# Decayed attention: q and k parts laid out rows first in DRAM, and scratch buffers overlaid so that weighted scores do not wait for stores

## The chip, the cores and the metric

The kernel runs as one launch on the 8 cores of one Trainium2 chip. Each core gets one of two batches and one quarter of its tokens to write out; nothing is exchanged between cores, so each computes the first attention of its batch for all 1024 tokens. The time is that of the slowest core in device microseconds, the median of three runs.

TensorE is PE in the rows (PEld its weight loads), VectorE DVE, ScalarE ACT, GpSimd POOL, SyncE SP. SPq and ACTq rows are transfers issued by SP and ACT.

## The reference, cut to what matters

The program is two transformer layers: attention with decayed scores, a routed feed-forward, a state space mixer, and routed experts. The change touches only the first of the four.

```python
def _L0_attn_ref(x, Wq, bq, Wk, bk, Wv, bv, Wo, bo, alpha):
    DT = 1.0
    N_HEAD = 16
    B, T, D = x.shape                      # 2, 1024, 128
    H = N_HEAD
    hd = D // H                            # 8
    scale = hd ** (-0.5)
    q = (x @ Wq.T + bq).reshape(B, T, H, hd)
    k = (x @ Wk.T + bk).reshape(B, T, H, hd)
    v = (x @ Wv.T + bv).reshape(B, T, H, hd)
    scores = jnp.einsum('bqhd,bkhd->bhqk', q, k) * scale
    idx = jnp.arange(T)
    lag = jnp.abs(idx[:, None] - idx[None, :]).astype(jnp.float32)
    decay = jnp.exp(-alpha * lag * DT)
    scores = scores * decay
    attn = jax.nn.softmax(scores, axis=-1)
    out = jnp.einsum('bhqk,bkhd->bqhd', attn, v).reshape(B, T, D)
    return out @ Wo.T + bo
```

## The kernel before, in words

A head has only 8 rows of queries and keys. To keep float32 accuracy with bf16 products, `head_projections` (L601) splits q and k into three bf16 parts, and a product of two split numbers is a stack of part pairs: 64 rows of contraction, in which query part a meets key parts 0 to 2 (or 0 and 1 for the last a). Building such a stack means repeating rows over partitions, and this goes by way of DRAM: the parts are stored once and loaded several times into other partitions.

There are two sets of parts. The **plain** ones (`t.plain`, DRAM tensors `q_parts` and `k_parts`) give scores with queries as rows; VectorE multiplies these by the decay and takes row maxima. The **folded** ones (`t.parts`, DRAM `q_folded` and `k_folded`) have the decay, which is exponential in the distance, multiplied into q and k, and give the same weighted scores with keys as rows, for blocks on one side of the diagonal.

The 16 heads go in four groups g of four, each group as two pairs e = 0, 1. `decayed_attention` (L766) runs over 128 units k (one head by 128 queries); a group has 32 units, a chunk c has 8 (four heads by 256 queries).

- TensorE: `scores(k)` (L928) two units ahead of VectorE. Ten units behind, `weights`: for the first two key blocks of a chunk `turn` transposes the weighted scores (L941), for the other six `across` (L973) multiplies folded parts. Two units further behind, `values` (L998). One program order, so a wait in one of these holds the others.
- VectorE: folding products (L1019 to L1034), then one weighting per unit (L1051). Chunks use two buffers `held` in turn.
- ScalarE: exponentials (L1062), two per unit.
- GpSimd: issues the first key loads, makes the folded third parts (L858), lowers scores by row maxima (L862), copies values (L903).

Stores: SP stores the plain parts of the first two pairs (`store_plain`, L694 and L696, part by part), then their folded parts (`store_folded`, L705 and L707); ACT stores the plain parts of the other six pairs; SP then their folded ones. `FOLDED_STORED` is the count at which the six folded stores of the first two pairs have landed, twice that means all twelve. Loads: `load_queries` (L725) and `load_folded` (L748, L750) on SP, with `load_folded` for g = 0, e = 1 on ACT; `load_keys` (L735, L736) on POOL for g = 0, on SP later. SP's and ACT's first `load_folded` wait for `FOLDED_STORED`.

SBUF is a single arena. `t.prod` (folding products), `t.parts` and `t.plain` lie one behind the other over `t.qf`, `held[1]`, the second q and k buffer and `t.probsT`. Hence, in front of VectorE's unit 8 (the first that writes `held[1]`), in front of ScalarE's exponentials, and in front of SP's loads for g = 1, a wait for all stores:

```python
                if k == CHUNK:
                    dve.wait_ge(m.folded_stored, 2 * FOLDED_STORED)
```

Of the kernel before, what the change touches and what calls it, by code (L numbers as in the profile page):

```python
# [109 lines left out]
def build(nc, att_in, ffn_in, mix_in, exp_in, row_in, x_in, out):  # L110
# [4 lines left out]
    with ctx:  # L115
# [394 lines left out]
def attention_tiles(m):  # L510
# [15 lines left out]
    held = [None, None]  # L526
    held[0] = take(2 * HELD).rearrange("p (i c) -> p i c", i=2)
    first = take(3 * T).bitcast(BF16)
    t.kf_pairs = take(2 * 4 * SIDE)
    t.kf = t.kf_pairs.bitcast(BF16).rearrange("p (u q c) -> p u q c", u=2, q=2)  # L530
    t.vstat = take(2 * QB * HG * 32).rearrange("p (u k h c) -> p u k h c", u=2, k=QB, h=HG)
# [6 lines left out]
    temps = at  # L538
    t.qf = take(2 * 2 * SIDE).bitcast(BF16).rearrange("p (u q s t) -> p u q s t", u=2, q=2, s=2)
    held[1] = take(2 * HELD).rearrange("p (i c) -> p i c", i=2)  # L540
    second = take(3 * T).bitcast(BF16)
    t.held = held
    (q0, k0), (q1, k1) = both_halves(first), both_halves(second)
    t.q, t.k = [q0, q1], [k0, k1]
    t.probsT = take(PROBS * HG * 2 * P).rearrange("p (u e q t) -> p u e q t", u=PROBS, e=2, q=2)
    t.prod = ar[:, temps:temps + 6 * SIDE].rearrange("p (x t) -> p x t", x=3)
    temps += 6 * SIDE
    t.parts = ar[:, temps:temps + 3 * NPART * SIDE].bitcast(BF16).rearrange("p (a x t) -> p a x t", a=NPART, x=3)
    temps += 3 * NPART * SIDE
    t.plain = ar[:, temps:temps + NPART * T].bitcast(BF16).rearrange("p (i a t) -> p i a t", i=2, a=NPART)  # L550
    assert max(at, temps + NPART * T) <= ar.shape[1], (at, temps + NPART * T)
# [49 lines left out]
def head_projections(m, hC, mod):  # L601
# [4 lines left out]
    s_q, s_k, s_v = m.sem("q_summed"), m.sem("k_summed"), m.sem("v_summed")  # L606
    s_first, s_second, s_third = m.sem("part1_ready"), m.sem("part2_ready"), m.sem("part3_ready")
    s_rest, s_full, s_turned, s_bias = m.sem("rest_ready"), m.sem("qk_full"), m.sem("bias_turned"), m.sem("bias_ready")
# [8 lines left out]
    with nc.Block() as block:  # L617
        @block.tensor
        def _(pe):
            nc.tensor.matmul(turned, t.by_row[:, 0], m.att[:, bq:bq + 2], start=True, stop=True).then_inc(s_turned, 1)  # L620
# [34 lines left out]
        def _(dve):  # L655
# [12 lines left out]
            dve.wait_ge(s_turned, 1)  # L668
# [8 lines left out]
            for s in range(NSUP):  # L677
                dve.wait_ge(s_v, s + 1)
# [11 lines left out]
def store_plain(m, queue, t, a, pairs, stored):  # L690
# [3 lines left out]
    queue.dma_start(m.q_parts[pairs, a].rearrange("x d q t -> x (d q) t"), t.plain[rows, 0, a, :]).then_inc(stored, 16)  # L694
    for s in range(NSUP):
        queue.dma_start(m.k_parts[pairs, s, a].rearrange("x d q t -> x (d q) t"),  # L696
                        t.plain[rows, 1, a, s * SUP:(s + 1) * SUP]).then_inc(stored, 16)


def store_folded(m, queue, t, x, a, pairs):  # L700
# [3 lines left out]
    if x == 0:  # L704
        queue.dma_start(m.q_folded[pairs, a].rearrange("x d q t -> x (d q) t"), t.parts[rows, a, 0]).then_inc(m.folded_stored, 16)  # L705
    else:
        queue.dma_start(m.k_folded[pairs, a].rearrange("x d q t -> x (d q) t"),  # L707
# [4 lines left out]
PLAIN_QUERIES, PLAIN_KEYS = 16 * 2 * NPART, 16 * 2 * 2  # L712
# [4 lines left out]
def load_queries(m, sp, t, g, e, loaded, parts=range(NPART)):  # L717


    for a in parts:  # L720
        n = NPART if a < NPART - 1 else NPART - 1
        src = m.q_parts[2 * g + e, a].rearrange("d q t -> d (q t)").unsqueeze(0).broadcast_to([n, HD, 2 * T])
        for s in range(2):
            at = KT * s + a * NPART * HD
            sp.dma_start(t.q[g % 2][at:at + n * HD, e, :, :].rearrange("p q t -> p (q t)"), src).then_inc(loaded[e], 16)  # L725


def load_keys(m, sp, t, g, e, loaded):

    third = (NPART - 1) * NPART * HD  # L730
    for s in range(2):
        k = m.k_parts[2 * g + e, s].rearrange("a d q t -> (a d) (q t)")
        at = KT * s
        out = t.k[g % 2][:, e, :, :].rearrange("p q t -> p (q t)")
        sp.dma_start(out[at:at + third], k.unsqueeze(0).broadcast_to([NPART - 1, NPART * HD, 2 * SUP])).then_inc(loaded[e], 16)  # L735
        sp.dma_start(out[at + third:at + STACK], k[0:(NPART - 1) * HD]).then_inc(loaded[e], 16)  # L736


def load_folded(m, sp, t, g, e):


    q, k = (parts[2 * g + e].rearrange("a d q t -> a d (q t)") for parts in (m.q_folded, m.k_folded))
    keys = k.rearrange("a d c -> (a d) c")
    at = KT * e + LINE
    for a in range(NPART):
        n = NPART - a
        rows = slice(at, at + n * HD)
        sp.dma_start(t.qf[rows, g % 2].rearrange("p q s t -> p (q s t)"),  # L748
                     q[a].unsqueeze(0).broadcast_to([n, HD, 4 * SIDE])).then_inc(m.folded_loaded[e], 16)
# [1793 lines left out]
```

## Time and profile before

| | us |
|---|---|
| median of 3 runs | 669.05 (667.39 to 670.76) |
| the profiled execution, as timed | 669.29 |
| its span on the slowest core, core 6 | 667.5 |
| spans of the 8 cores | 661.3 to 667.5 |

Busy shares of the span on core 6: PE 70%, DVE 63%, ACT 56%, POOL 37%. The medians of the two dies are 664.9 and 664.8 us at a clock of 0.796 and 0.795. All positions below are us from the start of the span of core 6. Busy time is a sum over stages; an idle stretch is read from a stage's own rows, and the rows also name what ended it.

### The profile page before, as it was taken

The page shows a single profiled execution, that of the slowest core. Times are in us where ns is not written, and L with a number is a line of the kernel's source. Part 1 is how long each engine was busy: PE and PEld are TensorE (multiplying, and loading weights), DVE is VectorE, ACT ScalarE, POOL GpSimd, SP SyncE. Part 2 cuts the span into 40 slices and gives each one's busy share as a digit, 9 for nine tenths or more (in the row PEclk, how much of TensorE's full clock was granted, in tenths as well). Part 3 has the DMA queues.
Part 4 walks back from the last instruction along what each step waited for, and adds up shares of the span by engine and source line. Part 5 has one row for each costly group of instructions (what it writes and reads, how often), then busy time and mean ns, then how long its engine had stood idle before and what let it go on. Part 6 is the DMA issues. An engine that isn't in the chain of part 4 may idle for free. (4 is left out here: it accounts for less than half of the span.)

```text
span 667.5 us, 8925 instructions; the slowest of 8 cores (661.3 to 667.5 us)
## 1 busy us (share of the span) xinstructions
PE 468.4 (70%) x2952; PEld 233.0 (35%) x2952; DVE 417.2 (63%) x850; ACT 371.1 (56%) x646; POOL 249.6 (37%) x390
## 2 busy tenths in 40 slices
PE   3603000699999999997549978996986537776698
PEld 2400000344434343434316655633543111111476
DVE  3685000688888888823654658455666989997432
ACT  4560000489989899895532323306736758775542
POOL 3456100366566665664001126000230248886100
PEclk9955555699999999998558996995995855555599
DMA  8122153151332410000000000000007000000000
GB/s 258 64 87 101 46 121 136 58 107 66 86 87 72 102 46 1 2 1 1 0 0 1 0 0 1 1 0 0 1 0 289 1 0 0 1 0 0 1 0 9
DMA packets 7350, 29.20 MB, mean 44 GB/s; under 512 B 1896, under 2 KB 2792, under 8 KB 6536
## 3 DMA queue, kind: packets, MB, share of 16 engines
q1 hardware_dynamic: 5281, 26.04, 12.7%
q10 hardware_dynamic: 1063, 2.06, 1.3%
q0 software_dynamic: 960, 0.53, 0.3%
q8 instruction: 24, 0.39, 0.2%
q14 instruction: 22, 0.18, 0.1%
HBM read 23.38 MB, written 5.24 MB: 43 GB/s over the span
## 5 line engine op out<-in xcount | busy, mean ns | idle before, releaser
L1051 DVE CUSTOM_DVE_ANT_0 attention_arena<-bank,attention_arena 128x1024 f32<-128x1024 f32 x128 | 149.8, 1222 | 87.0 <-DMA k_folded<-attention_arena 53.5
L1062 ACT ACTIVATE attention_arena<-bank 128x512 f32<-128x512 f32 x256 | 139.3, 596 | 89.4 <-PE bank L941 80.5
L862 POOL TENSOR_TENSOR attention_arena<-attention_arena 128x256 f32<-128x256 f32 x128 | 77.1, 613 | 116.1 <-DVE attention_arena L1051 115.4
L928 PE MATMUL bank<-attention_arena 64*128 64x512 bf16 x256 | 51.8, 404 | 90.0 <-DVE attention_arena L1051 58.3
L998 PE MATMUL bank<-attention_arena 128*32 128x256 f32 x1024 | 81.6, 391 | 0.5 <-ACT raw L1078 0.3
L928 PEld LDWEIGHTS bank<-attention_arena 64*128 64x128 bf16 x256 | 12.5, 95 | 101.6 <-DVE attention_arena L1051 65.2
L2266 POOL TENSOR_TENSOR mixer_arena<-mixer_arena 128x1024 f32<-128x1024 f32 x16 | 37.5, 2347 | 21.1 <-ACT mixer_arena L2209 21.1
L973 PE MATMUL bank<-attention_arena 51*128 51x256 bf16 x384 | 37.8, 275 | 4.7 <-POOL attention_arena L894 2.6
L2220 ACT ACTIVATE bank<-mixer_arena 128x1024 f32<-128x1024 f32 x32 | 35.7, 1115 | 8.3 <-DVE mixer_arena L2250 8.3
L2182 PE MATMUL bank<-mixer_arena,ident 128*128 128x512 f32 x32 | 33.2, 1141 | 8.1 <-POOL mixer_arena L2275 8.0
L1800 POOL TENSOR_TENSOR scaled_low<-ffn_tile,scaled_high 128x512 fp32r<-128x512 f32 x8 | 10.3, 1290 | 75.8 <-ACT scaled_high L1861 75.8
L941 PE MATMUL bank<-ident,attention_arena 128*128 128x128 f32 x256 | 36.7, 289 | 0.0
L2173 PE MATMUL bank<-mixer_arena,sel_n 96*128 96x512 bf16 x32 | 16.5, 620 | 24.7 <-DVE mixer_arena L2232 13.6
L941 PEld LDWEIGHTS bank<-ident,attention_arena 128*128 128x128 f32 x256 | 28.8, 146 | 13.2 <-ACT attention_arena L1062 12.8
L998 PEld LDWEIGHTS bank<-attention_arena 128*32 128x32 f32 x1024 | 20.3, 108 | 37.5 <-ACT attention_arena L1062 24.9
L2244 DVE CUSTOM_DVE_ANT_0 mixer_arena<-bank,mixer_arena 128x768 f32<-128x768 f32 x32 | 29.4, 955 | 2.5 <-POOL mixer_arena L2266 0.2
L973 PEld LDWEIGHTS bank<-attention_arena 51*128 51x128 bf16 x384 | 11.2, 94 | 46.3 <-ACT attention_arena L1062 39.3
L1584 ACT ACTIVATE scaled_n_high<-ffn_tile 128x512 fp32r<-128x512 f32 x16 | 10.1, 632 | 28.5 <-DVE ffn_tile L1556 28.5
L1125 POOL TENSOR_TENSOR w_low<-ffn_tile,w_high 128x1024 fp32r<-128x1024 f32 x2 | 4.8, 2400 | 53.0 <-ACT w_high L1118 53.0
L1556 DVE TENSOR_TENSOR ffn_tile<-ffn_n,bank 128x512 f32<-128x512 f32 x16 | 10.9, 688 | 19.7 <-PE bank L1475 19.7
L2443 ACT ACTIVATE ex_tmp<-bank,late 128x256 f32<-128x256 f32 x36 | 15.1, 469 | 14.6 <-PE bank L2399 14.4
L2209 ACT ACTIVATE mixer_arena<-bank 128x1024 f32<-128x1024 f32 x16 | 16.4, 1023 | 10.9 <-PE bank L2173 10.9
(369 smaller groups left out, 1007.3 us busy)
## 6 DMA issues: line engine op xcount, KB each, us to landing
late<-exp_w SPq DMA_DIRECT2D x1, 4694.5 KB, 16.3
ffn_tile<-ffn_w SPq DMA_DIRECT2D x1, 3072.0 KB, 17.7
attention_arena<-q_parts SPq DMA_DIRECT2D x32, 96.0 KB
attention_arena<-k_folded SPq DMA_DIRECT2D x7, 288.0 KB
k_folded<-attention_arena SPq DMA_DIRECT2D x3, 576.0 KB
attention_arena<-k_folded SPq DMA_DIRECT2D x7, 192.0 KB
attention_arena<-k_parts SPq DMA_DIRECT2D x12, 96.0 KB
att_tile<-att_w SPq DMA_DIRECT2D x1, 1037.0 KB, 8.2
```

The lines of the kernel that those rows point to most:

```text
L862: nc.gpsimd.tensor_tensor(own(k), own(k), t.rowmax[:, k % 32:k % 32 + 1].broadcast_to([P, 2 * P]), ALU.subtract).then_inc(z.lowered, 1)
L928: mm = nc.tensor.matmul(score[k % 2][:, h * SUP:(h + 1) * SUP], t.q[g % 2][rows, e, u % 2, i * P:(i + 1) * P], t.k[g % 2][rows, e, u % 2, ...
L941: mm = nc.tensor.transpose(tile[:, (2 * q + i) * P:(2 * q + i + 1) * P], own(k)[:, s * P:(s + 1) * P], m.ident[:, :])
L973: mm = nc.tensor.matmul(tiles[tile_of(b, e) % 3][:, q * 2 * P:(q + 1) * 2 * P], t.kf[rows, g % 2, q, keys:keys + P], t.qf[rows, g % 2, q, ...
L998: mm = nc.tensor.matmul(pv[32 * h:32 * (h + 1), :], t.vstat[:, g % 2, j, h, :], t.probsT[:, b % PROBS, h // 2, h % 2, :], start=(s == 0), ...
L1051: nc.vector.tensor_tensor_reduce(weighted(k), score[k % 2][:, :], t.decay[:, start:start + T], 1.0, NEG, ALU.mult, ALU.max, t.rowmax[:, k ...
L1062: nc.scalar.activation(t.probsT[:, b % PROBS, e].rearrange("p q t -> p (q t)"), tiles[tile_of(b, e) % 3], ACT.Exp).then_inc(z.emptied, 1)
L2173: mm = nc.tensor.matmul(psB[:, a:c], t.sel[:, n, :], t.stack[:, a:c], start=True, stop=True)
L2182: nc.tensor.matmul(y, m.ident[:, :], t.g_read[:, n % 2, :, :].rearrange("p h t -> p (h t)"), start=False, stop=n == DS - 1, skip_group_che ...
L2220: nc.scalar.activation(dA[h][:, :], t.span[:, h, :], ACT.Exp, scale=t.A[:, h * DS + n:h * DS + n + 1]).then_inc(z.decayed, 1)
L2244: nc.vector.tensor_tensor_reduce(g, dA[h][:, 0:LEAD], g, 1.0, 0.0, ALU.mult, ALU.add, t.carry[:, at:at + 1]).then_inc(z.folded, 1)
L2266: nc.gpsimd.tensor_tensor(t.g[:, n % GB, 1, :], t.Bs[:, n % BB, :], t.u[:, 1, :], ALU.mult).then_inc(z.pool_driven, 1)
```

## The change

Three things, all in the first attention.

1. The four DRAM tensors change their order of dimensions. Before, part comes ahead of row; now row (HD) comes ahead of part, and in `k_parts` the half of the tokens comes outermost. A store then names 16 or 48 rows outermost where it named 2 or 6 pairs. A load of a repeated query part names 8 rows outermost and the 2 or 3 copies inside; keys are loaded with six transfers per pair instead of four, with rows in the same new order, so that each row of the contraction still meets its partner.
2. The arena is rearranged: `prod` overlays only `held[1]`, `plain` only `qf`, `parts` only the second buffers `kf1`, `plain1` and `vstat1`; `probsT` is moved out from under all of them.
3. The waits follow: VectorE's unit 8 waits for the third folded part to be made instead of for all stores; ScalarE's exponentials wait for no store of their own; the first `load_folded` on SP and ACT also waits for the plain stores of the other pairs. The second `kf` and `vstat` buffers, cleared before at the start of `head_projections`, are cleared by POOL in front of unit 24, after all folded stores; the loads of folded parts for g = 1 wait for that.

```diff
-        m.q_parts = nc.dram_tensor("q_parts", [NH // 2, NPART, HD, 2, N], BF16).ap()
-        m.k_parts = nc.dram_tensor("k_parts", [NH // 2, 2, NPART, HD, 2, SUP], BF16).ap()
-        m.q_folded = nc.dram_tensor("q_folded", [NH // 2, NPART, HD, 2, 2 * SIDE], BF16).ap()
-        m.k_folded = nc.dram_tensor("k_folded", [NH // 2, NPART, HD, 2, 4 * SIDE], BF16).ap()
+        m.q_parts = nc.dram_tensor("q_parts", [NH // 2, HD, NPART, 2, N], BF16).ap()
+        m.k_parts = nc.dram_tensor("k_parts", [2, NH // 2, HD, NPART, 2, SUP], BF16).ap()
+        m.q_folded = nc.dram_tensor("q_folded", [NH // 2, HD, NPART, 2, 2 * SIDE], BF16).ap()
+        m.k_folded = nc.dram_tensor("k_folded", [NH // 2, HD, NPART, 2, 4 * SIDE], BF16).ap()
...
-            nc.gpsimd.memset(t.kf_pairs, TWO_ONES)
-            nc.gpsimd.memset(t.vstat[:, :, :, :, :], 0.0)
+            nc.gpsimd.memset(t.kf0_pairs, TWO_ONES)
+            nc.gpsimd.memset(t.vstat[0][:, :, :, :], 0.0)
...
-    queue.dma_start(m.q_parts[pairs, a].rearrange("x d q t -> x (d q) t"), t.plain[rows, 0, a, :]).then_inc(stored, 16)
+    queue.dma_start(m.q_parts[pairs, :, a].rearrange("x d q t -> (x d) q t"), t.plain[rows, 0, a, :]).then_inc(stored, 16)
...
+def repeated(parts, a, n):
+    return parts[:, a].rearrange("d q t -> d (q t)").unsqueeze(1).broadcast_to([HD, n, parts.shape[2] * parts.shape[3]])
+def several(parts, n):
+    return parts[:, 0:n].rearrange("d a q t -> d a (q t)")
...
             sp.wait_ge(m.folded_stored, FOLDED_STORED)
+            sp.wait_ge(m.rest_stored, NPART * PART_STORED)
             load_folded(m, sp, t, 0, 0)
...
+                if k == 24:
+                    pool.wait_ge(m.folded_stored, 2 * FOLDED_STORED)
+                    nc.gpsimd.memset(t.kf1_pairs, TWO_ONES)
+                    nc.gpsimd.memset(t.vstat[1][:, :, :, :], 0.0).then_inc(z.v_ready, 1)
+                    pool.wait_ge(z.v_ready, CLEARED)
...
                 if k == CHUNK:
-                    dve.wait_ge(m.folded_stored, 2 * FOLDED_STORED)
+                    dve.wait_ge(z.third3, 3)
...
             act.wait_ge(m.folded_stored, FOLDED_STORED)
+            act.wait_ge(m.rest_stored, NPART * PART_STORED)
             load_folded(m, nc.scalar, t, 0, 1)
-            act.wait_ge(m.rest_stored, NPART * PART_STORED)
-            act.wait_ge(m.folded_stored, 2 * FOLDED_STORED)
             for b in range(UNITS):
                 exps(b)
```

On SP, around the first loads of folded parts (`x d (q)` are the outer sizes of the DRAM side of a store). Before:

```order
L705 DMA q_folded<-attention_arena 2x16x1536 [waits att_third3]
L707 DMA k_folded<-attention_arena 2x16x3072 [waits att_third3]
L748 DMA attention_arena<-q_folded 24x1x3072 [waits folded_stored]
L750 DMA attention_arena<-k_folded 24x6144
L748 DMA attention_arena<-q_folded 16x1x3072
L750 DMA attention_arena<-k_folded 16x6144
L748 DMA attention_arena<-q_folded 8x3072
L750 DMA attention_arena<-k_folded 8x6144
L705 DMA q_folded<-attention_arena 6x16x1536
L707 DMA k_folded<-attention_arena 6x16x3072
```

And in the changed kernel:

```order
L715 DMA q_folded<-attention_arena 16x2x1536 [waits att_third3]
L717 DMA k_folded<-attention_arena 16x2x3072 [waits att_third3]
L767 DMA attention_arena<-q_folded 24x1x3072 [waits rest_stored,folded_stored]
L769 DMA attention_arena<-k_folded 24x6144
L767 DMA attention_arena<-q_folded 16x1x3072
L769 DMA attention_arena<-k_folded 16x1x6144
L767 DMA attention_arena<-q_folded 8x3072
L769 DMA attention_arena<-k_folded 8x6144
L715 DMA q_folded<-attention_arena 48x2x1536
L717 DMA k_folded<-attention_arena 48x2x3072
```

The order on the queue is the same; the outermost size of each store and one wait moved. On POOL, in front of unit 24 (the rows follow the four small steps on the maxima of chunk 2), before:

```order
L883 TENSOR_TENSOR attention_arena<-attention_arena 128x4 [waits pool_step]
L883 TENSOR_TENSOR attention_arena<-attention_arena 128x4
L862 TENSOR_TENSOR attention_arena<-attention_arena 128x256 [waits att_weighted] x6
L894 COPY attention_arena<-attention_arena 3x2x256 [waits att_emptied,att_lowered]
L894 COPY attention_arena<-attention_arena 3x2x256 [waits att_lines_spread]
```

And in the changed kernel:

```order
L905 TENSOR_TENSOR attention_arena<-attention_arena 128x4 [waits pool_step]
L905 TENSOR_TENSOR attention_arena<-attention_arena 128x4
L923 MEMSET attention_arena 128x3072 [waits folded_stored]
L924 MEMSET attention_arena 128x1024
L884 TENSOR_TENSOR attention_arena<-attention_arena 128x256 [waits att_weighted,att_v_ready]
L884 TENSOR_TENSOR attention_arena<-attention_arena 128x256 [waits att_weighted] x5
```

The wait for all folded stores, which stood on DVE and ACT, now stands here, with two clears behind it.

## Rows read from the trace of the kernel before

**Rows 1.** Stages: window, its length, busy us of PE, PEld, DVE, ACT, POOL, clock, DMA share, GB/s.
```profile
67.30:120.60 53.30, 0.51 (x2) 0.00 (x1) 0.00 (x0) 0.00 (x0) 2.14 (x10) 0.50 0.33 97
120.60:275.00 154.40, 150.00 (x1664) 66.17 (x1668) 129.93 (x221) 135.71 (x256) 94.56 (x243) 0.97 0.26 67
```
**Rows 2.** Waits: who waited for whom: us in total, times, longest.
```profile
DVE attention_arena L1051 <- DMA k_folded<-attention_arena: 53.5, 1, 53.5
POOL attention_arena L735 <- DMA k_parts<-attention_arena: 15.4, 1, 15.4
```
**Rows 3.** Timeline up to the stall: start, us, engine, line, operation.
```profile
46.01 10.23 POOL L858 TENSOR_TENSOR attention_arena<-attention_arena 128x1536 bf16<-128x1536 f32 x3 [1.93 <-ACT attention_arena L1092]
...
47.78 1.35 ACTq L694 DMA_DIRECT2D q_parts<-attention_arena  x1
...
50.59 0.25 DVE L1038 RECIPROCAL rowg<-rowg 128x16 f32<-128x16 f32 x1
...
56.27 2.13 SPq L707 DMA_DIRECT2D k_folded<-attention_arena  x1
...
59.42 1.04 PE L928 MATMUL bank<-attention_arena 64*128 64x512 bf16 x4 [6.70 <-DMA attention_arena<-q_parts]
```
**Rows 4.** The stall, its end, and the first folded product in the timeline.
```profile
81.39 0.72 SPq L748 DMA_DIRECT2D attention_arena<-q_folded  x1
...
85.43 0.27 ACTq L750 DMA_DIRECT2D attention_arena<-k_folded  x1
...
98.56 0.78 SPq L707 DMA_DIRECT2D k_folded<-attention_arena  x1
120.62 1.23 DVE L1051 CUSTOM_DVE_ANT_0 attention_arena<-bank,attention_arena 128x1024 f32<-128x1024 f32 x1 [53.48 <-DMA k_folded<-attention_arena]
120.66 4.28 SPq L725 DMA_DIRECT2D attention_arena<-q_parts  x6
...
121.77 1.22 DVE L1051 CUSTOM_DVE_ANT_0 attention_arena<-bank,attention_arena 128x1024 f32<-128x1024 f32 x1
...
121.91 0.61 PE L928 MATMUL bank<-attention_arena 64*128 64x512 bf16 x2 [54.10 <-DVE attention_arena L1051]
...
128.76 0.56 PE L973 MATMUL bank<-attention_arena 51*128 51x256 bf16 x4
```
**Rows 5.** Transfers by stretch: window, its length, clock, busy share of 16 DMA engines, GB/s.
```profile
60.00:80.00 20.00, 0.50 0.15 58
...
96.00:112.00 16.00, 0.50 0.38 155
...
139.00:147.00 8.00, 1.00 0.81 135
```
**Rows 6.** The same for the us in which the clock rises.
```profile
129.00:130.00 1.00, 0.94 0.21 66
```
**Rows 7.** A transfer of the page's last part: KB, us from issue to landing.
```profile
out_channels<-xC SPq DMA_DIRECT2D x1, 128.0 KB, 1.7
```
**Rows 8.** Timeline of SP's issues for group 1 and later, and unit 32.
```profile
136.98 1.09 SPq L748 DMA_DIRECT2D attention_arena<-q_folded  x1
...
153.28 4.19 SPq L725 DMA_DIRECT2D attention_arena<-q_parts  x6
...
163.72 3.58 SPq L736 DMA_DIRECT2D attention_arena<-k_parts  x1
...
197.80 4.18 SPq L725 DMA_DIRECT2D attention_arena<-q_parts  x6
```
**Rows 9.** VectorE's weighting of unit 32, in the timeline.
```profile
154.58 1.22 DVE L1051 CUSTOM_DVE_ANT_0 attention_arena<-bank,attention_arena 128x1024 f32<-128x1024 f32 x1
```
**Rows 10.** POOL's lowering, of the page's groups: busy us, mean ns | idle before, releaser.
```profile
L862 POOL TENSOR_TENSOR attention_arena<-attention_arena 128x256 f32<-128x256 f32 x128 | 77.1, 613 | 116.1 <-DVE attention_arena L1051 115.4
```
**Rows 11.** The two clears on POOL, in the timeline.
```profile
16.47 5.22 POOL L634 MEMSET attention_arena<- 128x6144 f32 x1 [4.98 <-POOLq L484]
21.62 2.08 POOL L635 MEMSET attention_arena<- 128x2048 f32 x1
```

More of the change, by code:

```diff
@@ L619, in _ @@
         def _(pe):
[L620 removed]
+            nc.tensor.matmul(turned, t.by_row[:, 0], m.att[:, bq:bq + 2], start=True, stop=True).then_inc(s_v, 1)
             for s in range(NSUP):
@@ L704, in store_folded @@
     if x == 0:
-        queue.dma_start(m.q_folded[pairs, a].rearrange("x d q t -> x (d q) t"), t.parts[rows, a, 0]).then_inc(m.folded_stored, 16)
+        queue.dma_start(m.q_folded[pairs, :, a].rearrange("x d q t -> (x d) q t"), t.parts[rows, a, 0]).then_inc(m.folded_stored, 16)
     else:
-        queue.dma_start(m.k_folded[pairs, a].rearrange("x d q t -> x (d q) t"),
+        queue.dma_start(m.k_folded[pairs, :, a].rearrange("x d q t -> (x d) q t"),
                         t.parts[rows, a, 1:3].rearrange("p x t -> p (x t)")).then_inc(m.folded_stored, 16)
@@ L720, in load_queries @@
+def load_queries(m, queue, t, g, e, loaded, parts=range(NPART)):
     for a in parts:
         n = NPART if a < NPART - 1 else NPART - 1
-        src = m.q_parts[2 * g + e, a].rearrange("d q t -> d (q t)").unsqueeze(0).broadcast_to([n, HD, 2 * T])
         for s in range(2):
             at = KT * s + a * NPART * HD
[L725 to L736, printed above, removed]
@@ L739, in load_folded, with load_keys @@
-def load_folded(m, sp, t, g, e):
-    q, k = (parts[2 * g + e].rearrange("a d q t -> a d (q t)") for parts in (m.q_folded, m.k_folded))
-    keys = k.rearrange("a d c -> (a d) c")
+            queue.dma_start(t.q[g % 2][at:at + n * HD, e, :, :].rearrange("p q t -> p (q t)"),
+                            repeated(m.q_parts[2 * g + e], a, n)).then_inc(loaded[e], 16)
+def load_keys(m, queue, t, g, e, loaded):
+    for a in range(NPART):
+        n = NPART if a < NPART - 1 else NPART - 1
+        for s in range(2):
+            at = KT * s + a * NPART * HD
+            queue.dma_start(t.k[g % 2][at:at + n * HD, e, :, :].rearrange("p q t -> p (q t)"),
+                            several(m.k_parts[s, 2 * g + e], n)).then_inc(loaded[e], 16)
@@ L744, in load_folded @@
+def load_folded(m, queue, t, g, e):
     at = KT * e + LINE
@@ L747, in load_folded @@
         rows = slice(at, at + n * HD)
-        sp.dma_start(t.qf[rows, g % 2].rearrange("p q s t -> p (q s t)"),
-                     q[a].unsqueeze(0).broadcast_to([n, HD, 4 * SIDE])).then_inc(m.folded_loaded[e], 16)
-        sp.dma_start(t.kf[rows, g % 2].rearrange("p q c -> p (q c)"), keys[0:n * HD]).then_inc(m.folded_loaded[e], 16)
+        queue.dma_start(t.qf[rows, g % 2].rearrange("p q s t -> p (q s t)"),
+                        repeated(m.q_folded[2 * g + e], a, n)).then_inc(m.folded_loaded[e], 16)
+        queue.dma_start(t.kf[g % 2][rows].rearrange("p q c -> p (q c)"),
+                        several(m.k_folded[2 * g + e], n)).then_inc(m.folded_loaded[e], 16)
         at += n * HD
@@ L843, in _ @@
                     sp.wait_ge(z.filled, 17 * 4 * (g - 1))
+                else:
+                    sp.wait_ge(z.v_ready, CLEARED)
                 for e in range(2):
```

65 lines of the change are left out of this document (34 added, 31 removed).

## The prediction, made before the changed kernel was run

> **What bounds the kernel now.** I read the stages first, then the waits, then the timeline around the longest wait, and last the transfers under it. The stages [rows 1] show one that does nothing: from 67.3 to 120.6 us TensorE is busy for 0.51 us, VectorE and ScalarE for none, POOL for 2.14. The stage behind it, the attention proper, keeps TensorE busy 150.0 of 154.4 us. The waits [rows 2] name what ended the gap: VectorE's weighting waited once, 53.5 us, for stores of `k_folded`.
>
> The timeline dates it. VectorE is free at 50.8 us [rows 3], but the scores of pair e = 1 come only at 59.4, when its queries have landed [rows 3]. Eight units later it stops; unit 8 starts at 120.62, when all folded stores are down [rows 4], although the last of them was issued at 98.56 [rows 4]. Behind it TensorE resumes at 121.91 and reaches its first folded product (`across`, unit 12 on its program) at 128.76 [rows 4]. That moment is my mark: from it on everything runs in one pipeline, so by as much as it comes earlier, the kernel ends earlier.
>
> Why are the stores slow? [rows 5] From 60 to 80 us the stores in flight end up being those whose outermost size is 2, and 0.15 of the 16 engines is busy, 2.4 of them, moving 58 GB/s. From 96 to 112 us there are only those with an outermost size of 6: 0.38 of 16 is 6.1, at 155 GB/s, so 25 GB/s for each. The share follows the outermost size of the DRAM side.
>
> By the Trainium skill, DMA: Bandwidth & Descriptors, section "Why a DMA increments its semaphore by 16 and not by 1", the number of engines is the largest up to 16 that divides the outermost sizes of both sides. The trace agrees, 2 and 6 engines against shares of 0.15 and 0.38.
>
> **The change, part by part.** I follow the chain to the mark, then to the next group.
>
> *The last folded store of the first pairs.* It waits for POOL's third part, 46.01 + 10.23 = 56.24 us, and is issued at 56.27 [rows 3]. POOL comes to that work after key loads, 12 now where it had 8; it begins them when the plain stores are down, 15.4 us of waiting now [rows 2], which on more engines ends some 2 us earlier, and pays 4 more issues. I cost the two at nothing together; the 1.93 us that POOL waited for ScalarE in front of L858 [rows 3] cover an error of that size. The store itself took until 81.39, when SP and ACT went on [rows 4]. With an outermost size of 16 it has 192 KB to move on 16 engines; the nearest row is a store of 128 KB over all rows, 1.7 us from issue to landing [rows 7]. With 0.7 us of issue and somewhat more data I take 3.0 us: 59.3. The plain stores of the other pairs, for which the loads now wait as well, are issued by ACT from 47.8 [rows 3] and in the same way should be down before 59; that new wait costs nothing unless ACT's nine issues drag, and up to 3 us if they do.
>
> *The folded loads of group 0.* 12 transfers: per pair 48 rows of 6 KB and 48 rows of 12 KB, 864 KB, for both 1728 KB or 1.77 MB. Nearest row: the same 12 transfers for group 1, which moved 135 GB/s from 139 to 147 us at a share of 0.81 [rows 5], having begun to be issued at 136.98 [rows 8], so 2 us or a little more before data flowed at that rate; I take 2.5. 1.77 MB at 135 GB/s are 13.1 us. They land at 59.3 + 2.5 + 13.1 = 74.9. Bounds: 8 engines (the new outermost size of the repeated loads) at 25 GB/s each [rows 5] give 200 GB/s, 8.9 us, 70.7. At the rate per busy engine of rows 5, 135 / (0.81 x 16) = 10.4 GB/s, 8 engines give 83 GB/s, 21.3 us, 83.1. I take the middle value because it is the same data to the same rows.
>
> *What else could be last at the mark.* VectorE no longer waits at unit 8; it may start at 50.9 and needs 1.15 us a unit (120.62 to 121.77 [rows 4]), so units 0 to 12 are done at 65.8. POOL can lower only after 56.2: eight units at 0.61 us [rows 10] and the steps on the maxima, about 64. ScalarE is free once its six loads are issued, which took from 81.39 to 85.70 [rows 4], so at 59.3 + 4.3 = 63.6. Transposes and the first exponentials take TensorE to about 67.3. So the mark cannot come before 67.3, and the loads at 74.9 are what comes last. Gain at the mark: 128.76 - 74.9 = 53.9 us.
>
> *The clock.* At the mark before, the clock was just rising, from 0.50 to 1.00 (1.2 and 2.4 GHz), since the us from 129 on has 0.94 [rows 6]: 7.1 us after TensorE had resumed [rows 4]. Now it waits up to 7.6 us directly in front of the mark, so the full pipeline starts at 1.2 GHz. If it stays there for 7.1 us again, TensorE, which is the busy engine of this stage, does about half the work of that time: a loss of 3.5 us at most, and none if the clock is already up. I take 2.3, since part of that time TensorE will have been waiting for its partners anyway.
>
> *The next group.* All folded stores must be down before SP loads group 1 and before POOL clears. 2.65 MB on 16 engines at 25 GB/s are 6.6 us, mixed with the loads; issued behind them, at 63.6 to 68, I put them down at 80 to 82. SP then issues 24 transfers of about 0.65 us, 15.7 us (20 took from 120.66 to 136.98 [rows 4, 8], 0.8 each with some in full queues; the six query loads in 4.28 [rows 4] are 0.71 each, and key loads are shorter): pair 0 lands at about 91, pair 1 at 100. Unit 32 was weighted at 154.58 [rows 9], 25.8 us after the mark, now 74.9 + 2.3 + 25.8 = 103.0. Slack 3 us or more. POOL's two clears cost half of 5.22 + 2.08 [rows 11], 3.7 us, on an engine that is busy 94.6 of 154.4 us [rows 1]; unit 24's lowering is wanted ten units later, 11 us or more. Nothing there, and 3.7 us at most if it is not caught up. Folded parts of group 1, issued behind these, land at about 110, wanted 12 units after unit 32, at 117. In later groups SP has 36 issues at 0.65 = 23 us inside the 44.5 us from one group's start to the next (153.28 to 197.80 [rows 8]). Nothing.
>
> *Sum.* -53.9 + 2.3 = -51.6 us. The profiled execution took 669.3, so 617.7; the median is only 0.2 lower. I say **617.5 us**.
>
> **A rule against the change.** The loads go into few partitions: 8, 16 or 24 rows each. Rows 5 show that when 0.81 of the engines are busy with them, they move 135 GB/s, less than 6 engines do with stores, 155. Something other than the number of engines holds them, so more engines don't help, and the first rival rests on that.
>
> The Trainium skill, SBUF — State Buffer, section "Door 1: The DMA port swizzle", says that four neighbouring partitions share a port and bandwidth goes by the ports that a transfer reaches; its figure of 27.2 GB/s a port would give an 8-row transfer 54 to 82 GB/s whatever the engines. By that rule alone, with the 24-, 16- and 8-row transfers one after another on each queue, I estimate the loads at some 8 to 16 us, around my middle value.
>
> **Rivals.** (1) *The folded loads are slow*, at 83 GB/s: landing 83.1, gain 45.7 - 2.3, **626 us**. For it: the low rate per busy engine. Against: the same bytes went at 135 with other splits. (2) *They are quick*, and other work bounds the mark at 67.3 to 70.7: gain 58 to 61.5 less 1 to 2, **610 us**. For it: they come from two queues into different partitions. (3) *The transfers do not spread*; only the overlay works. Then the stores land when they did, at 81.39 and 120.6, folded loads are in by about 100, but group 1's plain loads still start at 120.66 and pair 1 of it, issued until 136.98 [rows 8], lands at 139; the first unit on it, unit 34, came two weightings after unit 32 [rows 9], at 156.9, so the gain is 17.9 us: **651 us**. For it: only an inference from shares ties the engines to the outermost size. (4) *Slower*: issuing. Issues of k loads took up to 3.58 us when queues were full [rows 8], and there are now 36 of them per group. If every one took more than 44.5 / 36 = 1.24 us, each group would be bounded by SP; the gain of 51.6 over three groups is gone from 61.7 / 36 = 1.7 us. At 2 us it costs 3 x 27.5 = 82 us: **700 us**. Against: short issues are 0.6 to 0.7, the long ones stood behind transfers on 2 engines. (5) *Group 1 comes late*, stores down at 90: pair 1 lands at 108 for 103 + 2, 4 more, **622 us**.
>
> **How the numbers follow.** Forecast 0.58, rival 1 0.13, rival 2 0.14, rival 3 0.06, rival 4 0.03, rival 5 0.06. The range reaches from rival 2's lower end, 606, to rival 1 with the clock's and the clears' bounds, 632; it leaves out 0.09 and some tail. A difference of 0.5%, 3.3 us, is about what a measurement can tell from none: faster 0.96, within 0.01, slower 0.03.
>
> **What would show it.** DVE's wait on `k_folded` gone; between 57 and 60 us SP's first `load_folded`; TensorE's first `across` between 71 and 83, ended by a landing of `q_folded` or `k_folded` loads; clock 0.5 until some us after; a share over 0.8 while the last six folded stores run; no wait on `k_parts` at unit 32; POOL's clears with no TensorE wait behind them; everything after 275 us as before, moved. I would be wrong if the stores still took over 10 us or the group starts waited for loads.

## The result, and the profile after

The changed kernel takes 619.36 us in the median (618.9 to 647.26, 4 runs), the kernel before beside it 669.39. The ratio is 0.9252, 95% interval 0.9222 to 0.9283. I said 617.5 us in 606 to 632. In some executions, with any of the kernels, several cores run at a lower clock behind the attention and need 368 to 373 us there for 362 to 365, so the ratios and the medians further down leave out those in which this slowed a whole die, and a few us are read from the two moments that follow.

For the parts of the change I use two moments that every core shows: its first value product, about 1 us behind the first folded product of my mark, and its last. The row of the line of the value products gives both, at the end, on the slowest core of each kernel (count, ns of one, first start to last). The kernel before, core 6:

```profile
L998 PE MATMUL bank<-attention_arena x1024: 377/379/404, 129.5 to 302.8; 128*32 128x256 f32 x171
```

After, core 4, as all rows of after below:

```profile
L1025 PE MATMUL bank<-attention_arena x1024: 377/403/635, 77.9 to 252.8; 128*32 128x256 f32 x171
```

The first comes 51.6 us earlier, the attention is 1.6 us longer (174.9 for 173.3), and the rest as long as before (364.3 for 364.7). In the mean of the eight cores: 127.1 to 75.3, and 173.3 to 174.7.

The waits after, which answer to [rows 2]:

```profile
DVE attention_arena L1078 <- PE bank L955: 35.4, 38, 7.5
...
POOL attention_arena L756 <- DMA k_parts<-attention_arena: 16.2, 1, 16.2
...
PE bank L955 <- DMA attention_arena<-k_parts: 13.7, 1, 13.7
...
PE bank L1000 <- DMA attention_arena<-k_folded: 7.7, 1, 7.7
```

The wait of 53.5 us for stores is gone. What waits for transfers now is TensorE: 13.7 us for the first plain keys, 7.7 at the mark. The timeline, which answers to [rows 3, 4]:

```profile
37.93 6.65 POOL L756 DMA_DIRECT2D attention_arena<-k_parts  x12 [16.18 <-DMA k_parts<-attention_arena]
...
47.43 10.23 POOL L880 TENSOR_TENSOR attention_arena<-attention_arena 128x1536 bf16<-128x1536 f32 x3 [2.85 <-ACT attention_arena L1119]
...
57.68 0.53 SPq L717 DMA_DIRECT2D k_folded<-attention_arena  x1
...
60.32 0.70 SPq L767 DMA_DIRECT2D attention_arena<-q_folded  x1
...
68.84 0.39 PE L955 MATMUL bank<-attention_arena 64*128 64x512 bf16 x2
76.89 0.61 PE L1000 MATMUL bank<-attention_arena 51*128 51x256 bf16 x4 [7.66 <-DMA attention_arena<-k_folded]
...
82.49 4.24 SPq L746 DMA_DIRECT2D attention_arena<-q_parts  x6
```

POOL's third parts still set the last store. It is down 2.6 us after its issue, where it had taken 25. TensorE's other work ends at 69.2 (68.84 + 0.39). It then has nothing until 76.89, when the last folded load has landed, and the next group's loads start 5.6 us behind the mark instead of 8 us ahead of it. The stretches, which answer to [rows 5, 6] (window, length, PE, PEld, DVE, ACT, POOL, clock, DMA share, GB/s):

```profile
57.00:61.00 4.00, 2.29 (x8) 0.31 (x6) 4.00 (x7) 0.00 (x0) 4.00 (x8) 0.50 0.24 52
64.00:74.00 10.00, 5.23 (x26) 3.80 (x24) 4.42 (x8) 3.45 (x6) 3.95 (x9) 0.67 0.96 290
...
69.00:72.00 3.00, 0.23 (x2) 0.00 (x0) 1.23 (x2) 0.54 (x1) 0.89 (x2) 1.00 1.01 324
72.00:82.00 10.00, 5.11 (x38) 1.49 (x42) 2.46 (x4) 2.62 (x5) 1.24 (x3) 0.50 0.56 191
82.00:83.00 1.00, 1.00 (x14) 0.23 (x9) 0.93 (x1) 0.64 (x2) 0.85 (x5) 0.88 0.00 0
```

With stores and loads together 0.96 of the engines are busy at 290 GB/s, where it had been 0.15 at 58. The clock stands at full from 69 to 72, at half from 72 to 82: it fell while TensorE stood, and the pipeline started on the half.

### The profile page after: what moved, and what is told of

Its sections match the earlier page's. It is cut to its first block and busy times, and to the rows that moved or that the text cites. A ratio compares the mean times of both kernels' runs of the same rounds, so it can differ in the third digit from the quotient of the medians.

```text
span 617.1 us, 8945 instructions; the slowest of 8 cores (610.5 to 617.1 us)
## 1 busy us (share of the span) xinstructions
PE 472.5 (77%) x2952; PEld 235.4 (38%) x2952; DVE 413.9 (67%) x850; ACT 371.1 (60%) x646; POOL 251.0 (41%) x396
## 5 line engine op out<-in xcount | busy, mean ns | idle before, releaser
L955 PE MATMUL bank<-attention_arena 64*128 64x512 bf16 x256 | 52.5, 408 | 25.8 <-DMA attention_arena<-k_parts 13.7
L1000 PE MATMUL bank<-attention_arena 51*128 51x256 bf16 x384 | 38.3, 278 | 12.3 <-DMA attention_arena<-k_folded 7.7
L2504 DVE TENSOR_TENSOR ex_tmp<-ex_tmp,bank 128x512 f32<-128x512 f32 x16 | 10.3, 684 | 18.9 <-PE bank L2437 18.4
```

What stands on the lines that cost most here:

```text
L955: mm = nc.tensor.matmul(score[k % 2][:, h * SUP:(h + 1) * SUP], t.q[g % 2][rows, e, u % 2, i * P:(i + 1) * P], t.k[g % 2][rows, e, u % 2, ...
L1000: mm = nc.tensor.matmul(tiles[tile_of(b, e) % 3][:, q * 2 * P:(q + 1) * 2 * P], t.kf[g % 2][rows, q, keys:keys + P], t.qf[rows, g % 2, q, ...
```

## Experiments

One core's positions move by up to 4 us from one execution to the next (core 4 has its first value product at 77.9 and 73.8 with the same kernel), so what a run changed is read from the means over the eight cores.

| kernel | median us (ratio) | first value product, mean (cores) | attention, mean |
|---|---|---|---|
| before | 669.4 | 127.1 (125.0 to 129.5) | 173.3 |
| changed | 619.3 (0.925) | 75.3 (73.0 to 77.9) | 174.7 |
| 1 layout alone | 631.5 (0.942) | 89.0 (87.6 to 91.6) | 173.3 |
| 2 overlay alone | 670.1 (0.999) | 103.8 (101.7 to 106.0) | 195.4 |
| 3 stores behind the loads | 617.8, two runs | 75.1 (73.0 to 77.2) | 175.0 |
| 4 copies outermost | 630.5 (0.938) | 82.6 (81.3 to 84.3) | 174.9 |
| 5 pair by pair | 626.6, one run | 80.5 (79.4 to 81.4) | 174.7 |
| 6 third parts on two engines | 615.5 (0.917) | 72.2 (71.3 to 73.8) | 173.7 |
| 7 TensorE kept busy | 620.0 (0.922) | 74.5 (72.7 to 76.3) | 173.3 |
| 8 clears twice | 624.9 (0.930) | 74.6 (72.4 to 76.7) | 178.4 |
| 9 both repairs (6 and 7) | 614.5 (0.919) | 73.7 (72.2 to 75.0) | 173.1 |
| 10 changed, again | 618.3 (0.925) | 75.2 (73.5 to 77.4) | 174.8 |

**1. The layout alone.** The kernel before with the new order of dimensions, old arena and waits.

```diff
-        m.k_folded = nc.dram_tensor("k_folded", [NH // 2, NPART, HD, 2, 4 * SIDE], BF16).ap()
+        m.k_folded = nc.dram_tensor("k_folded", [NH // 2, HD, NPART, 2, 4 * SIDE], BF16).ap()
...
-    queue.dma_start(m.q_folded[pairs, a].rearrange("x d q t -> x (d q) t"), t.parts[rows, a, 0]).then_inc(m.folded_stored, 16)
+    queue.dma_start(m.q_folded[pairs, :, a].rearrange("x d q t -> (x d) q t"), t.parts[rows, a, 0]).then_inc(m.folded_stored, 16)
```

> The kernel before with only the DRAM layout, and the stores and loads that go with it, of the change; arena and waits as before. Theory (both parts matter, and VectorE waits at unit 8 for all folded stores): in the changed kernel all folded stores were down and SP went on at 82.5 us, so unit 8 starts at about 82.5 instead of 120.6, a gain of 38: about 631 us. The first folded product comes 8 us later, at about 90.6, with no wait for a transfer in front of it. Rival (the layout alone does it, since VectorE could start late without harm): as the changed kernel, 619.

631.49 us, interval of the ratio 0.9355 to 0.9475, where the theory had 631 and the rival 619. Its waits still have the store, shorter:

```profile
DVE attention_arena L1061 <- DMA k_folded<-attention_arena: 21.4, 1, 21.4
```

On the slowest core, core 1, the value products run from 91.6 to 265.1. The first comes 38.1 us earlier in the mean, and the attention is no longer than before. The layout alone brings 38 of the 50 us.

**2. The overlay alone.** The changed kernel with the old order of dimensions, its stores and its loads.

```diff
-        m.k_folded = nc.dram_tensor("k_folded", [NH // 2, HD, NPART, 2, 4 * SIDE], BF16).ap()
+        m.k_folded = nc.dram_tensor("k_folded", [NH // 2, NPART, HD, 2, 4 * SIDE], BF16).ap()
...
-    queue.dma_start(m.q_folded[pairs, :, a].rearrange("x d q t -> (x d) q t"), t.parts[rows, a, 0]).then_inc(m.folded_stored, 16)
+    queue.dma_start(m.q_folded[pairs, a].rearrange("x d q t -> x (d q) t"), t.parts[rows, a, 0]).then_inc(m.folded_stored, 16)
```

> The changed kernel with the DRAM layout, stores and loads of before; arena and waits as changed. Theory (the transfers stay on 2 and 6 engines, so the wait comes back for the group 1 loads): all stores down at about 120.6, pair 1 of group 1 lands at about 139, unit 34 there instead of at 156.9: gain 18, about 651 us, with TensorE waiting for q or k loads in front of unit 32 or 34. Rival (the overlay alone does it): 619 to 625. DMA share should read 0.13 to 0.15 and 0.38 again while stores run alone.

670.12 us, ratio 0.9965 to 1.0013: nothing. The start is 23.3 us earlier, the attention 22.1 longer. The timeline of core 5, from the mark to group 1:

```profile
105.00 0.61 PE L990 MATMUL bank<-attention_arena 51*128 51x256 bf16 x4 [15.41 <-DMA attention_arena<-k_folded]
...
120.79 4.26 SPq L735 DMA_DIRECT2D attention_arena<-q_parts  x6
...
135.20 0.39 PE L945 MATMUL bank<-attention_arena 64*128 64x512 bf16 x2 [3.58 <-DMA attention_arena<-k_parts]
...
137.30 0.71 SPq L758 DMA_DIRECT2D attention_arena<-q_folded  x1
...
152.15 0.61 PE L945 MATMUL bank<-attention_arena 64*128 64x512 bf16 x2 [13.32 <-DMA attention_arena<-k_parts]
```

SP begins group 1 where it did before, at 120.8 [rows 4], since the stores are no faster, and has issued the last plain keys by 137. I let pair 1 land at 139. It landed at 152, 15 us behind that issue. The kernel before weights the first unit on that pair at 156.9, this one at 152.9, so of 23 us 4 are left here. In the mean of the cores the last value product comes about 1 us earlier than before, with a clock of 0.65 around this second stall (the last row below). The next group's loads took the gain back.

By the Trainium skill, DMA: Bandwidth & Descriptors, section "Why a DMA increments its semaphore by 16 and not by 1", a transfer issued by SP that uses k engines takes the lowest-numbered k. No row here names the busy engines. Most plain loads of this layout have an outermost size of 2 or 3, and the issues ended 15 us ahead of the landing while the share of all 16 engines was 0.46 from 130 to 150 us; that fits a queue on few engines, but does not show it.

```profile
130.00:150.00 20.00, 5.24 (x50) 1.35 (x46) 4.58 (x8) 4.87 (x10) 6.10 (x17) 0.65 0.46 101
```

**3. The stores behind the loads.** SP's last six folded stores wait for both folded loads of group 0, which then run without them.

```diff
+            for e in range(2):
+                sp.wait_ge(m.folded_loaded[e], FOLDED_LOADED)
```

> The changed kernel, where SP issues the last six folded stores only after both folded loads of group 0 have landed. Theory A (the loads hold themselves back, by the few partitions they go to, as the prediction's 135 GB/s had it): they land as before, at 75 to 77 on the slowest core, stores are down some 8 us later than now, time 619 to 621. Theory B (the stores issued right behind, 2.65 MB on the same engines, hold them back): the loads land at about 60.3 + 2.5 + 8.9 = 71.7 or earlier, stores at about 81, gain 4 to 5 us, about 615.

The first value product does not move, 75.1 for 75.3, as theory A had it. In the stretches of core 2, whose loads are issued at 59.54 and whose first folded product starts at 75.59, only the loads are left:

```profile
59.50:62.00 2.50, 1.42 (x6) 0.32 (x6) 2.50 (x5) 0.00 (x0) 2.50 (x6) 0.50 0.00 0
62.00:74.00 12.00, 5.99 (x28) 3.94 (x26) 5.64 (x10) 3.45 (x6) 4.93 (x15) 0.64 0.56 148
74.00:75.50 1.50, 0.00 (x0) 0.00 (x0) 0.00 (x0) 0.00 (x0) 0.00 (x0) 0.50 0.00 0
```

12.0 x 148 = 1776 KB is the whole of the loads. Ahead of it 2.5 us pass without data, behind it 1.6 until TensorE goes on: 4.1 us in which nothing moves. From issue to TensorE that is 16.1 us. In the mean of the cores it is 15.6, and 15.7 in the changed kernel, with stores beside the loads: the loads hardly notice them.

The Trainium skill, in the page named above, section "Anatomy of one DMA — SWDGE (gpsimd) path", puts a fixed cost of about 2.0 us on a transfer, most of it the confirmation of the last byte. It says so of transfers issued by GpSimd, and these come from SP and ACT. Rows 7 have less, 1.7 us for a whole transfer that SP issues. Around this set the trace shows 4.1 us in all, with the larger part ahead of the data, and around the sets of experiment 5 some 4 us with the larger part behind, 2.6 and 2.5.

**4. Copies outermost.** `repeated` names its 2 or 3 copies outermost; everything else as changed. The rows of the contraction then no longer meet their partners, and the attention's output is another.

```diff
-    return parts[:, a].rearrange("d q t -> d (q t)").unsqueeze(1).broadcast_to([HD, n, parts.shape[2] * parts.shape[3]])
+    return parts[:, a].rearrange("d q t -> d (q t)").unsqueeze(0).broadcast_to([n, HD, parts.shape[2] * parts.shape[3]])
```

> The changed kernel with the copies outermost again in the repeated loads of query parts (3 or 2, instead of 8 rows): rows of queries then meet other rows of keys, so the attention's products are not the reference's, but count, bytes and sizes of all transfers are. Theory (a load runs on as many engines as its outermost size): query loads go on 3 and 2 engines, engine 0 has some 330 KB of loads and 160 KB of stores, the folded loads land at 80 to 83 instead of 77, time 623 to 626. Rival (loads are bound by where they go, not by engines): 619.

The first value product comes 7.3 us later. The timeline of core 4:

```profile
47.63 1.03 PE L955 MATMUL bank<-attention_arena 64*128 64x512 bf16 x4 [17.73 <-DMA attention_arena<-q_parts]
...
56.29 1.03 PE L955 MATMUL bank<-attention_arena 64*128 64x512 bf16 x4 [7.63 <-DMA attention_arena<-q_parts]
...
60.27 0.76 SPq L767 DMA_DIRECT2D attention_arena<-q_folded  x1
...
82.02 0.61 PE L1000 MATMUL bank<-attention_arena 51*128 51x256 bf16 x4 [10.47 <-DMA attention_arena<-k_folded]
```

Pair 1's scores wait once more for their queries, which the changed kernel does not do. On this core the folded loads are issued when they were, and take 21.8 us to the mark for 16.6; in the mean of the cores they are issued 1.1 us later and take 21.9 for 15.7. The theory had the mark at 80 to 83. These are the same bytes to the same rows, and only the outermost size of the source is different, so it does set the speed. Of the 11 us in the total, 7.5 stand at the last value product (257.5 for 250.0); behind it nothing was changed.

**5. Pair by pair.** ACT's folded loads, of pair 1, wait until those of pair 0 have landed. SP's last six stores wait for both, as in experiment 3.

```diff
+            for e in range(2):
+                sp.wait_ge(m.folded_loaded[e], FOLDED_LOADED)
...
+            act.wait_ge(m.folded_loaded[0], FOLDED_LOADED)
             load_folded(m, nc.scalar, t, 0, 1)
```

> The changed kernel, where ACT issues the folded loads of pair 1 only after those of pair 0 have landed, and SP's last six stores wait for both. Pair 0's 885 KB then move alone. Theory (each pair is bound by the few partitions it goes to, pair 0 to partitions 3 to 50 and pair 1 to 67 to 114): pair 0 alone takes about as long as both together did, 12 to 14 us from the first issue, and both in turn 25 or more: first folded product at about 86, time some 9 us over the changed kernel. Rival (the 8 or 12 engines bound them, which the pairs share): pair 0 alone takes 7 to 8 us, both 15 to 17, first folded product at 76 to 79, time up by 0 to 3 us.

On core 4 pair 0 is issued at 58.11 and has landed at 68.56, pair 1 is in at 78.71: 10.4 and 10.2 us, 20.6 in turn, for 16.6 together in the changed kernel. The first folded product starts at 78.89.

```profile
59.50:66.00 6.50, 4.41 (x20) 2.37 (x18) 5.11 (x9) 0.00 (x0) 4.80 (x15) 0.50 0.62 136
66.00:70.00 4.00, 0.00 (x0) 0.00 (x0) 0.36 (x2) 0.00 (x0) 0.61 (x1) 0.50 0.01 0
70.00:76.25 6.25, 2.51 (x10) 1.67 (x10) 0.26 (x1) 3.22 (x6) 0.00 (x0) 0.50 0.61 143
76.25:78.75 2.50, 0.00 (x0) 0.00 (x0) 0.97 (x2) 0.00 (x0) 0.61 (x1) 0.50 0.00 0
```

Pair 0 moves its data in 6.5 us and pair 1 in 6.25, at 136 and 143 GB/s, where both together needed 12.0 at 148. So the theory is refuted: if the partitions that a pair goes to held it, a pair alone would have taken as long as both together. The rival, that the pairs share what holds them, has the mark right (76 to 79), and it would have been near with 7 to 8 us for pair 0's data; from issue to landing pair 0 took 10.4. Neither expectation counted the part in which nothing moves and which is paid twice: 1.4 us ahead of pair 0's data and 2.6 behind it, 1.4 and 2.5 for pair 1. A second queue and other partitions bring next to no rate here.

**6. Third parts on two engines.** VectorE makes the third folded parts of the two key tiles, behind its subtractions and in front of its gates, and POOL that of the queries.

```diff
-                for x, ready in ((0, 1), (1, 3)):
+                for x, ready in ((0, 3 if a == 2 else 1), (1, 3)):
...
-            for x in range(3):
-                pool.wait_ge(z.third2, x + 1)
-                nc.gpsimd.tensor_tensor(t.parts[:, 2, x], t.prod[:, x], t.parts[:, 1, x], ALU.subtract).then_inc(z.third3, 1)
+            pool.wait_ge(z.third2, 1)
+            nc.gpsimd.tensor_tensor(t.parts[:, 2, 0], t.prod[:, 0], t.parts[:, 1, 0], ALU.subtract).then_inc(z.third3, 1)
+            pool.wait_ge(z.third3, 3)
...
+            for x in (1, 2):
+                dve.wait_ge(z.third2, x + 1)
+                nc.vector.tensor_tensor(t.parts[:, 2, x], t.prod[:, x], t.parts[:, 1, x], ALU.subtract).then_inc(z.third3, 1)
```

> The changed kernel, where VectorE makes the folded third parts of the two key tiles, behind its subtractions and in front of its gates, and POOL only that of the queries. Theory (the chain to the first folded product goes through the third parts, the last store and the folded loads): third parts done at about 52.6 instead of 57.7, first folded product about 5 us earlier, and since TensorE then waits only 2 us or so in front of it, the clock stays up: 5 to 6.5 us less than the changed kernel, 613 to 614. Rival (something else is as late: lowering, group 1's loads): 0 to 2 us less.

615.47 us, ratio 0.9133 to 0.9202. The timeline of core 4:

```profile
46.42 6.13 DVE L1064 TENSOR_TENSOR attention_arena<-attention_arena 128x1536 bf16<-128x1536 f32 x2
...
53.15 0.75 SPq L717 DMA_DIRECT2D k_folded<-attention_arena  x1
...
56.00 0.71 SPq L767 DMA_DIRECT2D attention_arena<-q_folded  x1
...
71.87 0.61 PE L1000 MATMUL bank<-attention_arena 51*128 51x256 bf16 x4 [2.52 <-DMA attention_arena<-k_folded]
```

On this core the loads start 4.3 us earlier and the mark comes 5.0 earlier; in the mean of the cores the loads start 2.3 and the first value product comes 3.1 us earlier, for the 5 that I expected. So the third parts are the head of the chain. On five cores the attention lasts 173.1, on the others 174.4 to 175.5: on the former the clock was 1.00 from 72 to 78 us, on the latter it fell to 0.50.

**7. TensorE kept busy.** 14 float32 products, read by nobody, stand in front of the first folded product.

```diff
+    WARM = 14
...
+                    if c == 0:
+                        for _ in range(WARM):
+                            nc.tensor.matmul(pv, m.ident[:, :], m.raw[:, 0:2, :].rearrange("p n q -> p (n q)"), start=True, stop=True)
```

> The changed kernel, with 14 float32 products of 128x256 that nobody reads in front of TensorE's first folded product, so that it is busy while it waits for the loads. Theory (the clock fell in that wait and cost 1.6 us behind it): clock 1.00 through the wait, first to last value product 173.3 us instead of 174.9, time 617 to 618. Rival (the pipeline is held by other engines in those us): no change, 619.

The stretches of core 4 show a clock of 1.00 over the mark:

```profile
68.00:72.00 4.00, 4.00 (x21) 3.51 (x20) 0.97 (x2) 0.00 (x0) 0.61 (x1) 1.00 1.03 304
72.00:78.00 6.00, 4.96 (x51) 2.41 (x49) 2.38 (x5) 2.56 (x5) 0.61 (x1) 1.00 0.56 203
78.00:86.00 8.00, 8.00 (x96) 3.81 (x88) 6.45 (x12) 7.32 (x15) 5.13 (x15) 1.00 0.30 103
```

The attention lasts 173.1 on seven cores, as before the change (173.3), so the clock costs the changed kernel 1.4 to 1.6 us and nothing else lengthens it. The ratio, 0.9112 to 0.9328, is too wide to show this in the total.

**8. The clears twice.** POOL does both clears of the second buffers again.

```diff
+                    step(nc.gpsimd.memset(t.kf1_pairs, TWO_ONES))
+                    step(nc.gpsimd.memset(t.vstat[1][:, :, :, :], 0.0))
```

> The changed kernel with POOL's two clears in front of unit 24 done twice, 3.7 us more on POOL there. Theory (POOL has ten units of lead there and catches up): 619, no change. Rival (the clears are on the path, as lowering stops meanwhile): 622 to 623.

The second clears, 3.6 us, lengthen the attention by 3.7, where the theory had nothing. The timeline and a stretch of core 4:

```profile
91.73 2.67 POOL L923 MEMSET attention_arena<- 128x3072 f32 x1
94.46 0.95 POOL L924 MEMSET attention_arena<- 128x1024 f32 x1
95.47 2.66 POOL L925 MEMSET attention_arena<- 128x3072 f32 x1
98.07 0.95 POOL L926 MEMSET attention_arena<- 128x1024 f32 x1
99.10 3.47 POOL L884 TENSOR_TENSOR attention_arena<-attention_arena 128x256 f32<-128x256 f32 x6
102.63 1.27 POOL L916 COPY attention_arena<-attention_arena 3x512 bf16<-3x512 bf16 x2
...
103.96 0.39 PE L1002 MATMUL bank<-attention_arena 51*128 51x256 bf16 x4 [2.05 <-POOL attention_arena L916]
```

```profile
106.00:108.00 2.00, 2.00 (x14) 1.21 (x7) 1.23 (x2) 0.67 (x2) 1.86 (x9) 0.50 0.52 111
```

Behind the clears POOL lowers six units in a row and then copies lines that a folded product of TensorE waits for, the fifth behind the two transposes. In the changed kernel that copy is done at 104.48, and the same product starts at 106.22 with no wait:

```profile
103.21 1.27 POOL L916 COPY attention_arena<-attention_arena 3x512 bf16<-3x512 bf16 x2
...
106.22 0.39 PE L1000 MATMUL bank<-attention_arena 51*128 51x256 bf16 x4
```

So the single clears are free, with 1.7 us to spare, and experiment 7 agrees: with them the attention is as long as before the change. Of the second clears 2.05 us come out as TensorE's wait. Behind it the clock stood at 0.50 from 106 to 108 us, where the changed kernel has 1.00, and I put the rest of the 3.7 down to that; no run separates it.

**9 and 10. Both repairs, beside the changed kernel.** Experiment 6, and 6 products ahead of the mark; and the changed kernel, on the same chip.

```diff
+    WARM = 6
```

> The changed kernel with both of the small repairs: VectorE makes the third folded parts of the two key tiles, and TensorE multiplies into an accumulator that nobody reads, 6 products of float32 with 128 rows by 256 columns, in front of its first folded product. Theory: the two add up, since one makes the folded loads start 4 us earlier and the other only keeps the granted clock from falling. Third parts alone brought the first value product to 72.2 us in the mean of the cores, with a wait of 2.5 us for the loads; six products of about 0.9 us at the low clock or 0.45 us at the high one lie inside that wait. So: first value product 71.5 to 73.5, attention 173.1 to 173.5 long on the cores that are not disturbed, against 174 to 175.5 of the changed kernel, total 3 to 5 us under the changed kernel timed beside it, about 615. Rival: with so short a wait the clock does not fall in the first place, as five cores of the run with the third parts alone suggest; then the extra products gain nothing over it and cost up to 2 us where they outlast the wait: 617 to 618.

> The changed kernel unaltered, once more, to be timed on the same chip as the version with both repairs. Both theories: 618 to 621 us, ratio to the kernel before 0.922 to 0.929; it tells only how far single runs of the same program spread, and by how much the repaired version is better on one chip.

614.48 us (614.03 to 614.92, ratio 0.9174 to 0.9204) and 618.31 (0.923 to 0.9261), so the version with both repairs beats the changed kernel by 3.8 us on one chip. The attention lasts 173.1 or 173.2 on all eight cores, 1.7 less than in the changed kernel, and the first value product comes 1.5 earlier.

Whether the products add anything to experiment 6 is another question, and the rival has the better of it. The mean last value product is at 246.0 in experiment 6 and at 246.8 here, and the ratios, 0.917 and 0.919, overlap. The products evened the cores out, and took what they gave: on core 4 the first folded product comes at 74.05, without any wait, so there the products and not the loads were last. The timeline and the stretches of core 4:

```profile
69.42 1.58 PE L969 MATMUL bank<-ident,attention_arena 128*128 128x128 f32 x8
...
71.26 2.86 PE L992 MATMUL bank<-raw,ident 128*128 128x256 f32 x12
74.05 0.39 PE L1004 MATMUL bank<-attention_arena 51*128 51x256 bf16 x4
```

```profile
71.00:74.00 3.00, 3.00 (x15) 2.23 (x14) 1.23 (x2) 0.66 (x2) 1.18 (x2) 1.00 0.59 200
74.00:82.00 8.00, 8.00 (x97) 3.35 (x96) 6.96 (x12) 6.92 (x13) 4.67 (x15) 1.00 0.31 123
```

## Why the prediction was right, and where it was not

*The bound* held: one wait stood in front of everything, and by as much as the mark came earlier, the kernel ended earlier. Predicted at the mark 53.9, measured 51.9 between the two slowest cores and 52.2 in the mean of the eight (126.5 to 74.3). I had taken 128.76 of the slowest core as the start of the sum, 2.3 above the mean.

*The third parts.* I costed POOL's longer key issues at nothing against an earlier start, and that held. Core 4 has its third parts 1.4 us later than core 6 had them before (57.66 for 56.24), but that is the spread of the cores: in the mean they end at 55.9 for 56.4. POOL begins its key loads 3.2 us earlier in the mean, where I had said some 2, and then waits 2.7 to 2.9 us for ScalarE.

*The last store.* I allowed 3.0 us for it, it took 2.6.

*The folded loads.* The sum was right, 15.7 us in the mean for 15.6, its two terms were not, and that they offset each other is luck. I took 2.5 us as a lead and nothing behind the last byte; experiment 3 has 2.5 and 1.6 on core 2. I took 135 GB/s, it has 148. The 135 came from a stretch behind group 1's plain loads, and experiment 2 shows that in that layout plain loads could still be in the queues then (issued until 137, landed at 152).

*Other work at the mark.* TensorE's ended at 69.2 where I had 67.3; the loads came last, as said.

*The clock.* 2.3 predicted, 1.4 to 1.6 measured. The mechanism held (experiment 7); the clock stayed low for 5 us behind the mark, not 7.

*The next group.* The stores were down at 82.49, for 80 to 82. There was no wait for plain keys of group 1, and unit 32 came at 104.66, 27.8 us behind the mark, for 25.8 + 2.3. *The clears* cost nothing, as said, but my reason was wrong: I gave them 11 us of slack up to the unit's transposition, and the copy of lines, which TensorE needs sooner, leaves 1.7 (experiment 8). *Issuing*, rival 4: a group's 36 issues took some 22 us and held nothing.

*The rule against the change* said that the few partitions hold the loads and not the number of engines. Its rate was near, its reason does not stand as I put it. Pair 1 goes to other partitions than pair 0, so its loads should have added their own rate; two pairs at once moved 148 GB/s for the 136 and 143 of one alone (experiments 3 and 5). Experiment 4 shows that the outermost size of the source counts. What holds the loads is thus something that the pairs share. The engines are the candidate, since 0.56 of 16 is 9.0 busy, near the outermost size of 8. But each moved 16 GB/s where rows 5 have 25 with stores. Shared engines that take one narrow load after another, each held by its few rows, would look the same, and no run changed the number of rows; so this stays open. My estimate from the port figure of the Trainium skill, SBUF — State Buffer, section "Door 1: The DMA port swizzle", was 8 to 16 us for the loads. The 12.0 us of data lie inside.

*Rival 3* had its steps wrong. I priced the overlay alone at 17.9 us because I let pair 1 of group 1 land 2 us behind its last issue. It landed 15 us behind it, and the gain is nothing (experiment 2). I also had the folded loads in by about 100, and there they landed at 105.0; so the stretch from 96 to 112 us in rows 5 need not hold stores alone, though from 104 to 112 the share is the same 0.38. With the layout, the overlay adds 12.3 us (last value product 250.0 for 262.3): stores and loads of the next group are then both fast. The two parts are worth more together than apart, 38 and 1 against 50.

*The range* was drawn a little wider than its terms. Rival 2's lower end is 669.3 - 61.5 + 1 = 608.8 and not 606.

## What to carry to other kernels

An issue is not a landing: the last of a group may land 15 us behind it, so an early start is kept only if the next group's loads move up as well. For a dependent set of loads, add a fixed part on both sides (here 1.4 to 2.5 us before the first byte and 1.6 to 2.6 behind the last) to bytes over a rate taken from the same transfers elsewhere in the trace; set the edges of the stretch where the data start and stop, or dead time passes for a low rate. Compare means over the cores: here one core against another differed by 1.4 us where the means did not. To see whether an engine has slack for extra work, follow all its consumers, the small copies too, and double the work once on the chip.

## What was not expected of the hardware

TensorE's clock fell 3 us after its work ran out and came back 5 us behind the mark; 2.9 us of unread products kept it up on all cores, at about what they saved (experiment 9 beside 6). One pair's loads moved 136 and 143 GB/s on one queue, two pairs on two queues and into twice as many partitions 148.
